# A three-phase decoder layer: the end of cross-attention, the experts' second bias and the first expert step in another order

## The diff under test

In cross-attention's end: SyncE instead of GpSimd issues the load of the first table rows; VectorE instead of GpSimd adds the output bias to the last batch's residual; GpSimd puts two of its last eight entry stores behind the next-to-last o_split; VectorE splits the first quarter of the first expert's weights in step 31 and the second between the reciprocal and the scaling of step 30, and works on the loaded table behind the last hidden rows. In the experts: ScalarE multiplies the bias row by the weights in the third quarter, VectorE forms product * weight + weighted bias in one instruction, SyncE loads the second bias. In the first expert step: VectorE's parts of the table arithmetic stand in another order, ScalarE runs one Silu on a small tile ahead of the first gate, and SyncE and GpSimd do the table's load and the addition of the row numbers.

Left margins are cut by 8 columns:

```diff
@@ -1407,6 +1407,7 @@
...
 xb_ready = c.sem("a_xb_ready")
+last_xb_ready = c.sem("a_last_xb_ready")
@@ -1530,6 +1531,9 @@
                 store_h(batch_at(s, 2))
+        sp.wait_ge(entries_stored, 2 * FIRST_TILES * DMA)
+        sp.sem_inc(turn, 1)
+        sp.dma_start(table_sb[:, 0:FIRST_STEPS, :], table.rearrange("(p n) c -> p n c", p=P)[:, 0:FIRST_STEPS, :]).then_inc(table_loaded, DMA)
         store_x2(B - 1)
@@ -1638,11 +1642,6 @@
                 sums(s + 1)
-            if s == STEPS - 2:
-                pool.wait_ge(entries_stored, 2 * FIRST_TILES * DMA)
-                pool.sem_inc(turn, 1)
-                pool.dma_start(table_sb[:, 0:FIRST_STEPS, :], table.rearrange("(p n) c -> p n c", p=P)[:, 0:FIRST_STEPS, :]).then_inc(table_loaded, DMA)
-                add_out_bias(B - 1)
             if s:
@@ -1659,7 +1658,8 @@
             if s == STORING + 4:
-                store_entries(1, 0, FIRST_TILES - 8)
+                store_entries(1, 0, FIRST_TILES - 9)
+        store_entries(1, FIRST_TILES - 9, FIRST_TILES - 8)
         split_o(STEPS - 1)
@@ -1976,20 +1976,28 @@
-        def normalise(s):
-            bank = or_bank[s % 2]
+        def invert(s):
             dve.wait_ge(pv_done, s + 1)
...
                 dve.wait_ge(of_ready, s)
-            dve.reciprocal(rinv[:, :], bank[:, S:2 * S]).then_inc(rinv_ready, 1)
+            dve.reciprocal(rinv[:, :], or_bank[s % 2][:, S:2 * S]).then_inc(rinv_ready, 1)
+        def scaled(s):
             dve.wait_ge(rinv_ready, s + 1)
...
                 dve.wait_ge(osplit_ready, s)
-            dve.tensor_tensor(o_f[:, :], bank[:, 0:S], rinv[:, :], ALU.mult).then_inc(of_ready, 1)
+            dve.tensor_tensor(o_f[:, :], or_bank[s % 2][:, 0:S], rinv[:, :], ALU.mult).then_inc(of_ready, 1)
+        def normalise(s):
+            invert(s)
+            scaled(s)
...
             if t == 0:
-                dve.wait_ge(xb_ready, b + 1)
+                if b < B - 1:
+                    dve.wait_ge(xb_ready, b + 1)
+                else:
+                    dve.wait_ge(last_xb_ready, 1)
                 if b:
@@ -2157,6 +2165,9 @@
                     hidden(batch_at(s, 2), (hh // 2,))
+                if hh == 0 and s == STEPS - 1:
+                    dve.sem_inc(w1_ready, HCH)
+                    split_w1(0)
                 if hh == 0 and batch_at(s, 3) is not None:
@@ -2169,25 +2180,31 @@
                 row_maxima(s + 2)
-            if s >= 1:
+            if 1 <= s < STEPS - 1:
                 normalise(s - 1)
+            if s == STEPS - 2:
+                dve.wait_ge(x_loaded, B * DMA)
+                dve.tensor_tensor(xh[1][:, :, :], xh[1][:, :, :], out_bias[0:QR, :].unsqueeze(1).broadcast_to([QR, 2, D]),
+                                  ALU.add).then_inc(last_xb_ready, 1)
             if s == 11:
...
                 slots(28, 2)
+        invert(STEPS - 2)
+        split_w1(1)
+        scaled(STEPS - 2)
         normalise(STEPS - 1)
...
             choose(B - 2, B - 1, part)
-        dve.sem_inc(w1_ready, HCH)
-        split_w1(0)
-        dve.wait_ge(table_loaded, DMA)
-        dve.tensor_tensor(table_sb[:, 0:FIRST_STEPS, 0], table_sb[:, 0:FIRST_STEPS, 0],
-                          places["own_row"][:, :].broadcast_to([P, FIRST_STEPS]), ALU.add).then_inc(rows_ready, 1)
         for t in range(2):
...
         hidden(B - 1)
-        for q in range(1, HCH):
+        dve.wait_ge(table_loaded, DMA)
+        dve.tensor_tensor(table_sb[:, 0:FIRST_STEPS, 0], table_sb[:, 0:FIRST_STEPS, 0],
+                          places["own_row"][:, :].broadcast_to([P, FIRST_STEPS]), ALU.add).then_inc(rows_ready, 1)
+        for q in range(2, HCH):
             split_w1(q)
...
+one = c.sb("e_one", [QR, 1])
...
-y_row_ready, yw_ready = c.sem("e_y_row_ready"), c.sem("e_yw_ready")
+y_row_ready, b2w_ready = c.sem("e_y_row_ready"), c.sem("e_b2w_ready")
@@ -2358,7 +2376,7 @@
-        def step(st):
+        def step(st, k):
@@ -2367,16 +2385,23 @@
+            sp.wait_ge(y_ready, st + 2)
+            sp.sem_inc(slot_turn, 1)
+            load_b2(sp, expert, (k + 1) % 2)
...
         keep(1)
+        sp.wait_ge(entries_stored, 2 * N * DMA)
+        sp.sem_inc(slot_turn, 1)
+        sp.dma_start(table_sb[:, FIRST_STEPS:SPOTS, :], table.rearrange("(p n) c -> p n c", p=P)[:, FIRST_STEPS:SPOTS, :]).then_inc(table_loaded, DMA)
         sp.wait_ge(table_ready, 1)
@@ -2511,13 +2536,15 @@
                     load_b1(act, later, j)
-            act.wait_ge(y_ready, st + 3)
-            act.wait_ge(y_row_ready, st * 2 + 2)
-            act.activation(y_sb[:, j, :], y_sb[:, j, :], ACT.Copy, scale=y_weight[:, j:j + 1]).then_inc(yw_ready, 1)
-            load_b2(act, later, j)
+                if q == 2:
+                    act.wait_ge(b2_loaded[j], use(i, k, 0) * DMA)
+                    act.wait_ge(y_row_ready, st * 2 + 2)
+                    act.activation(b2_row[:, j, :], b2_row[:, j, :], ACT.Copy, scale=y_weight[:, j:j + 1]).then_inc(b2w_ready, 1)
...
+        act.activation(one[:, :], places["first_slot"][:, 0:1], ACT.Silu)
...
             j = k % 2
-            pool.wait_ge(yw_ready, st + 1)
+            pool.wait_ge(y_ready, st + 3)
             pool.wait_ge(y_row_ready, st * 2 + 2)
@@ -2568,26 +2595,26 @@
-        def step(st, i, k):
+        def rows_and_weights(st, i, k):
             j = k % 2
-            if k:
-                pool.wait_ge(t_ready, st + 2)
-                pool.sem_inc(fetch_turn, 1)
-                fetch(st + 2, j)
             pool.wait_ge(y_stored[j], use(i, k, 0) * DMA)
...
             pool.tensor_copy(y_weight[:, j:j + 1], table_sb[:, bass.ds(spot, 1), 1]).then_inc(y_row_ready, 1)
-            if k:
-                other = is_other(pool, st + 1)
-                with pool.If(other > 0):
-                    for q in range(HCH):
-                        split_w2(st + 1, q)
-                with pool.Else():
-                    same_weights(st + 1)
-            else:
-                same_weights(1)
+        def step(st, i, k):
+            pool.wait_ge(t_ready, st + 2)
+            pool.sem_inc(fetch_turn, 1)
+            fetch(st + 2, k % 2)
+            rows_and_weights(st, i, k)
+            other = is_other(pool, st + 1)
+            with pool.If(other > 0):
+                for q in range(HCH):
+                    split_w2(st + 1, q)
+            with pool.Else():
+                same_weights(st + 1)
             add_rows(st, i, k)
@@ -2603,21 +2630,26 @@
         fetch(2, 0)
+        rows_and_weights(0, 0, 0)
         pool.wait_ge(entries_ready, 1)
...
                 pool.indirect_dma_start(table, bass.IndirectOffsetOnAxis(ap=place[:, j, t:t + 1], axis=0), entry[:, j, t, :], None).then_inc(entries_stored, DMA)
-        pool.wait_ge(entries_stored, 2 * N * DMA)
-        pool.sem_inc(fetch_turn, 1)
-        pool.dma_start(table_sb[:, FIRST_STEPS:SPOTS, :], table.rearrange("(p n) c -> p n c", p=P)[:, FIRST_STEPS:SPOTS, :]).then_inc(table_loaded, DMA)
-        step(0, 0, 0)
+        same_weights(1)
+        add_rows(0, 0, 0)
+        pool.wait_ge(table_loaded, DMA)
+        pool.tensor_tensor(table_sb[:, FIRST_STEPS:SPOTS, 0], table_sb[:, FIRST_STEPS:SPOTS, 0],
+                           own_row[:, :].broadcast_to([P, SPOTS - FIRST_STEPS]), ALU.add).then_inc(rows_ready, 1)
         pool.wait_ge(rows_ready, 1)
@@ -2677,8 +2709,9 @@
             dve.wait_ge(y_stored[j], use(i, k, 0) * DMA)
-            dve.wait_ge(b2_loaded[j], use(i, k, 0) * DMA)
-            dve.tensor_tensor(y_sb[:, j, :], y_bank[j][:, :], b2_row[:, j, :], ALU.add).then_inc(y_ready, 1)
+            dve.wait_ge(b2w_ready, st + 1)
+            dve.scalar_tensor_tensor(y_sb[:, j, :], y_bank[j][:, :], y_weight[:, j:j + 1], b2_row[:, j, :], ALU.mult, ALU.add).then_inc(y_ready, 1)
@@ -2707,6 +2740,8 @@
...
-            SE = [1, MOE_STEPS, EXPERTS]
...
+        def begun_steps():
             then(dve.tensor_tensor(past_steps[:, :, :], past[:, :, :], n_steps[0:1, :].unsqueeze(1).broadcast_to(SE), ALU.mult))
...
+        def spots():
@@ -2764,11 +2802,13 @@
         add_bias(0, 0, 0, 1)
+        begun_steps()
         multiply(0, 0)
-        slots()
+        spots()
         add_bias(0, 1, 0, 1)
...
         multiply(0, 1)
+        slots()
         split_w2(1)
@@ -2777,9 +2817,6 @@
         finish(0, 0, 0)
-        dve.wait_ge(table_loaded, DMA)
-        dve.tensor_tensor(table_sb[:, FIRST_STEPS:SPOTS, 0], table_sb[:, FIRST_STEPS:SPOTS, 0],
-                          own_row[:, :].broadcast_to([P, SPOTS - FIRST_STEPS]), ALU.add).then_inc(rows_ready, 1)
         run(dve, step)
```

More of the change, by code:

```diff
@@ L2378, in _ @@
                         for k in (1, 2):
-                            step(i * 2 + k)
+                            step(i * 2 + k, k)
                 for j in range(2):
@@ L2530, in _ @@
                     act.sem_inc(slot_turn, 1)
-                    act.wait_ge(b2_loaded[j], (pairs + 2 - j) * DMA)
+                    act.wait_ge(b2_loaded[j], (pairs + 1) * DMA)
```

(4 more changed lines are left out.)

## The computation

```python
x = x + attention(layernorm(x))                    # 16 heads of 32
x = x + cross_attention(layernorm(x), ctx)         # 750 keys; scores + slope * distance; out @ Wo + bo
h = layernorm(x)
scores = h @ Wr.T + br                             # 8 experts
w = softmax(scores); idx = top_k(scores + biases_N, 2)
val = w[idx] / sum(w[idx])
for n in range(8):
    a, b = split(h @ Wl1[n] + bl1[n], 2)           # 512 -> 2 x 1024
    y[n] = (silu(a) * b) @ Wl2[n] + bl2[n]         # 1024 -> 512
x = x + sum over the two experts of val * y[n]
```

## The kernel as it stood

| | before |
|---|---|
| median of 3 runs | 1838.39 us |
| the profiled execution's own time | 1836.68 us |
| its span in the trace | 1835.0 us |
| mean granted TensorE clock | 0.97 |
| busy: PE, PEld | 1692.5 us, 1357.5 us |
| busy: DVE, ACT, POOL | 1074.3, 748.8, 759.1 us |
| PE busy, 1170 to 1180 / 1180 to 1190 / 1190 to 1200 / 1200 to 1210 us | 5.07 / 8.26 / 5.84 / 6.31 us |
| granted clock in the same stretches | 0.95 / 0.71 / 0.63 / 0.52 |
| PE busy, 1300 to 1400 / 1400 to 1500 / 1700 to 1800 us | 96.62 / 98.27 / 96.09 us |

### Its profile

One profiled execution on the slowest core, in us unless ns is written; L12 is line 12 of the kernel. 1 busy time (PEld: TensorE's weight loads), 2 busy tenths in 40 slices (PEclk: granted clock), 3 DMA queues, 4 the chain that ended last, 5 costly groups with the idle time before them and its releaser, 6 DMA issues. The chain is left out here.

```text
span 1835.0 us, 34716 instructions
## 1 busy us (share of the span) xinstructions
PE 1692.5 (92%) x11064; PEld 1357.5 (74%) x11064; DVE 1074.3 (59%) x1893; ACT 748.8 (41%) x1339; POOL 759.1 (41%) x856
## 2 busy tenths in 40 slices
PE   6997899999999987989999899789999999999997
PEld 5786678777777766767777677567778787887775
DVE  5553455565555544787888878564554545435553
ACT  3223342433333332656565464522442424224441
POOL 3000223323323331888887657532551515115541
PEclk9998999999999997999999899989999999999999
DMA  7736565665665745997887586235673737355763
GB/s 229 226 128 172 159 175 175 177 178 173 174 174 161 199 135 125 188 205 168 176 179 165 119 168 172 88 112 139 204 230 108 231 106 236 102 143 194 240 228 91
DMA packets 211745, 309.78 MB, mean 169 GB/s; under 512 B 21728, under 2 KB 151344, under 8 KB 207136
## 3 DMA queue, kind: packets, MB, share of 16 engines
q1 hardware_dynamic: 186656, 223.90, 45.9%
q0 software_dynamic: 15472, 41.14, 10.3%
q10 hardware_dynamic: 9504, 43.26, 6.5%
HBM read 224.56 MB, written 83.66 MB: 168 GB/s over the span
## 5 line engine op out<-in xcount | busy, mean ns | idle before, releaser
L1971 DVE TENSOR_REDUCE a_part_max<-a_s_bank 112x1 f32<-112x500 f32 (+1 forms) x384 | 234.4, 670 | 53.7 <-PE a_s_bank L1703 48.4
L1868 ACT ACTIVATE a_prob<-a_st_bank 125x448 f32<-125x448 f32 x384 | 196.8, 544 | 104.2 <-PE a_st_bank L1722 89.7
L2639 DVE TENSOR_TENSOR e_u_sb<-e_u_bank,e_b_row 128x512 f32<-128x512 f32 x134 | 92.3, 688 | 224.1 <-PE e_u_bank L2404 222.1
L2402 PE MATMUL e_u_bank<-e_w_hi,e_xT_hi 128*128 128x512 f32 x536 | 214.1, 399 | 1.1 <-DVE e_w_lo L2632 0.2
L2404 PE MATMUL e_u_bank<-e_w_hi,e_xT_lo 128*128 128x512 f32 x536 | 210.6, 393 | 0.0
L2403 PE MATMUL e_u_bank<-e_w_lo,e_xT_hi 128*128 128x512 f32 x536 | 210.2, 392 | 0.0
L2562 POOL DMA_INDIRECT out<-l_rows,e_y_row x33 | 52.9, 1604 | 315.1 <-ACT l_rows L2516 161.5
L2463 ACT ACTIVATE e_g_hi<-e_g_bank 128x256 fp32r<-128x256 f32 x133 | 51.1, 384 | 310.7 <-PE e_g_bank L2411 299.3
L1570 POOL TENSOR_TENSOR a_part_sum<-a_prob 125x448 f32<-125x448 f32 x128 | 147.8, 1159 | 52.5 <-ACT a_prob L1868 52.2
L876 POOL TENSOR_TENSOR m_prob_sum<-m_prob 112x224 f32<-112x224 f32 x128 | 85.1, 671 | 169.9 <-ACT m_prob L1084 169.4
L1574 POOL TENSOR_TENSOR a_part_sum<-a_part_sum,a_prob 125x448 f32<-125x448 f32 x100 | 116.2, 1162 | 14.3
(11 more groups left out here) (390 smaller groups left out, 4367.5 us busy)
## 6 DMA issues: line engine op xcount, KB each, us to landing
e_w_raw<-L_ffn_Wl SPq DMA_DIRECT2D x96, 512.0 KB, 8.8
e_b_row<-L_ffn_bl ACTq DMA_DIRECT2D x33, 1024.0 KB, 5.9
k<-m_kt_hi SPq DMA_DIRECT2D x48, 250.0 KB, 3.3
k<-m_kt_lo SPq DMA_DIRECT2D x48, 250.0 KB, 4.1
m_c_in<-ctx POOLq DMA_DIRECT2D x12, 896.0 KB, 6.7
m_q_st<-q SPq DMA_DIRECT2D x96, 112.0 KB, 3.1
m_k_st<-k SPq DMA_DIRECT2D x96, 112.0 KB, 3.1
v<-m_cv SPq DMA_DIRECT2D x48, 224.0 KB
```

Source lines behind the costliest of these rows:

```text
L1868: act.activation(prob[s % 2][:, hh, 2 * u:2 * u + 2, :], st_bank[n % SB][0:CR, 0:2 * S].rearrange("p (e q) -> p e q", e=2), ACT.Exp).then_ ...
L1971: dve.tensor_reduce(out, scores, AX.X, ALU.max).then_inc(s_free, 1)
L2402: pe.matmul(out, xT_hi[:, slot, k, :], w_h, start=(k == 0), stop=False)
L2639: dve.tensor_tensor(u_sb[:, q % 2, :, :], u_bank[q % 2][:, :].rearrange("p (h n) -> p h n", h=2), b1_row[:, slot, :, HC * q:HC * q + HC], ...
```

## Measured

Change in run time: -0.44%.

The changed kernel took 1832.01 us, the median of 11 runs (1822.21 to 1835.51), against 1838.39 us of the kernel before in 11 runs (1833.72 to 1845.84). The ratio is 0.9956, with a 95% interval from 0.9937 to 0.9975: 8.1 us of 1838.4 gained (1838.4 x 0.0044), where 19.8 were forecast. The same kernel run again beside the kernel before had the ratio 0.9940 (0.9921 to 0.9959), or 11.0 us. One profiled execution, that of the kernel with cross-attention's new end alone, ran at a granted clock of 0.645 and took 2413 us; no time of its trace is used, and its ratio comes from the ten other runs.

What follows compares the result with a forecast made beforehand. TensorE was taken to set the pace in the expert stage, busy 98 of every 100 us between 1400 and 1700. Savings of 11.5 + 1.3 + 4.8 + 1.4 + 0.8 = 19.8 us take 1838.4 to about 1818 us, range 1810 to 1827.

Steps and rivals of the forecast that it cites:

- The experts' steps: Expert stage, seven changes of expert: TensorE's waits of about 1.65 us each all go, -11.5 us.
- The step with the wait behind the table's load: Expert stage, TensorE's eighth wait (1.30 us), from VectorE waiting for the table: goes, -1.3 us.
- the last store: Kernel's end: without the 0.72 us weighting the last store starts 0.8 us earlier.
- The danger named: Experts' third quarter: 0.72 us of bias weighting holding up each of 33 steps, 24 us, would give 1843 us.
- Cross-attention's end: Last phase of cross-attention: projection about 3.9 us earlier, one weight split moved ahead, phase ends about 4.8 us earlier.
- the projection's start: Cross-attention's end, where TensorE waited 3.94 us for GpSimd's o_split: projection starts about 3.9 us earlier.
- one weight split less behind the hidden rows: Cross-attention's end: one of three splits (6.69 us) moves ahead, 0.9 us of the 4.8.
- The first expert step: First expert step: slot arithmetic behind the second product and Silu's table loaded early, -1.4 us.
- Two waits of TensorE for the gated product: First expert step: two waits, 1.4 us together, go.
- left this open with 2 to 3 us: Cross-attention's projection: shorter idle may keep TensorE's clock up, another 2 to 3 us; a moved wait costs as much.

## Looking back

### Why the prediction was right in the experts and wrong at cross-attention's end

The prediction was 1818 us, within 1810 to 1827, and the kernel took 1832.01 us. The direction was right; the gain was 8.1 us, and 11.0 when it was run again, not 19.8.

**The experts' steps: right, and near in size.** The prediction said that ScalarE, which waited for VectorE's biased sum before it could weight it, made TensorE wait 1.65 us at each of seven changes of expert, and that all seven waits would go with the new place of the weighting. From the third to the last step the time fell by 11.4 us (10.9 in the second execution) where 11.5 were forecast. That the sums agree so well is in part luck: six of the seven steps behind a change of expert took 17.8 to 18.1 us instead of 19.6 to 19.7, a gain of 1.8 us on average instead of 1.65, and the last one gained 0.4, since another wait of 1.27 us stood there, behind the transfer of the weights. In the second execution the last two gained 0.4 and 0.9. The step with the wait behind the table's load gave 2.2 us instead of 1.3, the last store 0.8 as forecast. With the experts' part alone the kernel had the ratio 0.9913 (0.9886 to 0.9939), a gain of 11.2 to 21.0 us, where 15.0 were forecast. The danger named, that weighting the bias row in the third quarter would hold up each step, didn't come: its 0.71 us lie in ScalarE's idle time.

**Cross-attention's end: the step that failed.** The prediction said that the projection would start 3.9 us earlier, since GpSimd has less to do in front of it, and that the phase would end 4.8 us earlier, since a weight split moves ahead. It named the 2.29 us of splitting that VectorE puts in between and took nothing off for them, neither for their own time nor for what GpSimd does at that time. Measured from the last query rows of cross-attention, an instruction of ScalarE that all traces have, the phase ended 1.6 us later (0.5 in the second execution), and with this part alone the kernel gained nothing: ratio 1.0012 (0.9986 to 1.0037).

The main cause of the missing gain is that VectorE's weight splits and GpSimd's instructions ran one after the other where the new order set them side by side, in two places; and one split more simply stood in the way. The first split, 2.29 us alone, met GpSimd's four sums and took 6.89 us, and GpSimd's cast behind it took 2.44 us instead of 0.37; that set VectorE's next work back by 1.7 us. The second split met nobody and took 2.22 us, but stood between the reciprocal and the scaling that GpSimd waited for, and cost another 2.0 us. The projection started 0.3 us earlier instead of 3.9. And since the row numbers were now added behind the hidden rows, the cast for the first fetch met two splits and took 4.32 us instead of 0.19, so TensorE waited 3.37 us for the fetched rows, and from the start of these splits to the phase's end it was 11.3 us. Of the 6.4 us between forecast and measurement about 3.6 are the late projection's, which the two early splits share, and about 2.8 the late fetch's. With the two early splits put back alone, the projection started 19.2 us after the last query rows instead of 22.4; how much of that is the collision and how much the second split's own time is read from the traces, as no kernel moved one of them alone. With the row numbers put ahead of the residual alone, the cast took 0.19 us, TensorE didn't wait for the rows, and the phase ended after 42.0 us instead of 45.9 (44.8 in the second execution). With both, it ended after 39.55 us, 4.8 us sooner than the 44.34 before, and the kernel had the ratio 0.9908 (0.9879 to 0.9938).

That 4.8 is also the forecast's figure is luck in its smaller part. The forecast had 3.9 us for the projection's start and 0.9 for one weight split less behind the hidden rows. The kernel with both edits has the first (4.0 us) but still all three splits there; its other 0.8 came from a faster projection, at a granted clock of 1.00 instead of 0.65. The split's part is real, but stands in another kernel: with two splits behind the hidden rows and the row numbers ahead of the residual, the way from the splits' start to the phase's end was 8.5 us instead of 9.6.

The Trainium skill, in SBUF — State Buffer, Summary: rules for kernel authors, says that where a VectorE instruction has two inputs in SBUF and a GpSimd instruction reads SBUF, the one that issues second blocks fully until the first is through. The trace agrees that one waits for the other: the split reads e_w_raw and e_w_hi, the cast reads one column of a table, and it ended 0.05 us behind the splits.

**The first expert step: a smaller miss.** Two waits of TensorE for the gated product, 0.56 and 0.82 us, did go. But behind the second a new wait of 0.88 us came, so the time from the first to the second expert transposition stayed at 18.94 us. And the stretch from the phase's end to the first transposition grew by 0.5 us. TensorE's first instruction came 2.52 us after VectorE's last one instead of 1.71, since GpSimd, whose fetches had been late, was the last to close the phase: its closing instruction lasted from 1205.0 to 1209.9 us (1188.9 to 1194.9 before). And more products ran at the lower clock: they came 0.43 us apart, instead of 0.23, for 6.0 us instead of 4.8, after a stretch in which the granted clock was 0.50 (1.2 GHz).

**The end: a term left out.** GpSimd waits in the changed kernel for the last store's landing before its closing instruction, which takes 6.3 us. Before, that one ran while the store was under way. The time from the end of the last store to the end of the span is 10.4 us instead of 8.31, and it is 10.3 to 10.9 in all profiled kernels with the new experts. No kernel without that wait alone was run; that it is the cause is read from the start of the closing instruction, 3.2 us behind the store instead of 0.9.

Together the misses of these three parts, against their 4.8, 1.4 and 0 of the forecast, are 6.4 + 1.9 + 2.1 = 10.4 us in the first execution of the change, less 0.9 that the step with the table's load gave more than forecast: 19.8 - 9.5 leaves 10.3 us behind the last query rows (10.2 in the trace, 10.6 in the second). The runs gave 8.1 and 11.0.

**What stays open.** The time to the last query rows lay between 1151.1 and 1173.9 us in the seven traces, and the longest one is that of a kernel whose cross-attention is wholly that of before. In three of the executions, that one among them, TensorE stood still for 2.2 to 2.3 us in the last step but one, with no wait in the profile and ScalarE and VectorE idle too. It isn't the change's doing as far as the traces show, and what causes it wasn't tried. The time between the last two query rows was 19.55 to 20.07 us in the kernels with the new end and without that stall, against 18.34 in the one execution before; whether that is the change's isn't shown either.

### What to carry to other kernels

Idle time of VectorE isn't free for an instruction with two inputs in SBUF while GpSimd works: look up what GpSimd does in the same stretch, and count the two durations one behind the other, for both engines. And an instruction that another engine's work hangs on is late by all that is put in front of it, even where the engine had been idle: here 2.2 us of splitting between reciprocal and scaling. An instruction of 0.2 us on GpSimd that a fetch hangs on belongs ahead of a row of such instructions, not behind its start. When a wait is moved to another engine, look at what that engine has to do after it: here 6.3 us of closing had run while a store was under way, and 2.1 us of them came out.

### What the runs showed of the hardware that wasn't expected

- A waiting engine wasn't let in between instructions that follow each other without a gap. VectorE's split waited for all four of GpSimd's sums (4.42 us) and GpSimd's cast for two splits (4.32 us) or three (6.52 us). By its recorded start, 1173.43 us, the split even came before the first sum at 1173.74. The Trainium skill, in SBUF — State Buffer, SBUF: two separate sides, gives the shared ports for the whole instruction to the one of the two that starts first. By the recorded starts that would be the split; the measured ends, 1178.16 us for the sums and 1180.32 for the split, show the sums first, so here the recorded starts don't tell the order and the ends do.
- GpSimd's closing instruction of a phase is long: 6.36 us at the kernel's end and 6.0 us at the end of cross-attention in the kernel before, where those of ScalarE and VectorE took under 0.8 us. In both places GpSimd had issued indirect transfers; whether they are the reason wasn't tried.
- The same wait ahead of the projection didn't always cost the same clock. After 3.50 us in the first execution of the change the products came 0.43 us apart (1.2 GHz) from the first on; after 3.62 us in the second they came 0.23 to 0.26 us apart for the first 1.7 us and then slowed down. From the projection's start to VectorE's first residual it was 7.83 and 6.79 us. The forecast had left this open with 2 to 3 us. With no wait ahead of the projection and a granted clock of 1.00 it was 6.78 us against 7.69 in the kernel before (0.65), so 0.9 us is what the clock gave back; and 1.1 of difference between two executions of one kernel is of that kind.
